# A graph-network kernel: the eq activation ahead of the eviction in the count stage, edge-weight loads on another queue in the last layer

## The diff under test

In the count stage ScalarE issues the `eq` activations that are due in a window ahead of that window's wait and eviction. In the last part the loads of the edge tiles move from ScalarE's queue to SyncE's, behind the chunk loads, together with the wait for the scatter. The last three turns come behind tiles 0, 1 and 2; before, the first of them stood in the loop over the chunks and the others behind tiles 0 and 2.

```diff
                 for w in range(NW):
+                    for b in due[w]:
+                        same(b)
                     act.wait_ge(win_r, w + 1)
                     nc.scalar.copy(A[:, :, cols(w)], ...).then_inc(win_out, 1)
-                    for b in due[w]:
-                        same(b)
...
+        weights = WT.rearrange("n o -> (n o)")
+        edge_rows = lambda j: weights[j * P * N:(j * P + 128) * N].rearrange("(p n) -> p n", n=N)
...
                     dense(ch)
+                sp.wait_ge(scat_sems[1], 16 * ET)
+                for j in range(T):
+                    if j >= RING:
+                        sp.wait_ge(w_used, j - RING + 1)
+                    sp.dma_start(wt[:, j % RING, :], edge_rows(j)).then_inc(w_in[j % RING], 16)
...
-                    if 3 <= i <= SC:
+                    if 3 <= i < SC:
                         turned(i - 3)
...
                 for j in range(JOINT):
                     tile(j)
-                    if j == 0:
-                        turned(SC - 2)
-                    if j == 2:
-                        turned(SC - 1)
+                    if j < 3:
+                        turned(SC - 3 + j)
...
                 act.wait_ge(dense_in, 64)
-                act.wait_ge(scat_sems[1], 16 * ET)
-                weights = WT.rearrange("n o -> (n o)")
-
-                def load(j):
-                    i = j % RING
-                    act.dma_start(wt[:, i, :], weights[...].rearrange("(p n) -> p n", n=N)).then_inc(w_in[i], 16)
...
                         nc.scalar.activation(y1[:, 0:w], PS[2][:, 0:w], ACT.Relu, bias=bl1[:, 0:1]).then_inc(a1, 1)
-                        if i <= RING:
-                            load(i - 1)
...
                 copy3(SC - 1)
-                for j in range(RING, T):
-                    act.wait_ge(w_used, j - RING + 1)
-                    load(j)
```

More of the change, by code:

```diff
@@ L1979, in _ @@
                 act.wait_ge(dense_in, 64)
-                act.wait_ge(scat_sems[1], 16 * ET)
-                weights = WT.rearrange("n o -> (n o)")
-                def load(j):
-                    i = j % RING
-                    act.dma_start(wt[:, i, :], weights[j * P * N:(j * P + 128) * N].rearrange("(p n) -> p n", n=N)).then_inc(w_in[i], 16)
                 def affine(ch):
```

## What the kernel has to compute

```python
edge_index = jnp.stack([src, dst])
h = jnp.maximum(_layernorm(x, axis=-1), 0.0)
x = x + _L0_gnn_ref(h, src, dst, L0_gnn_W, L0_gnn_a)          # attention over edges
...
x = x + _L1_gnn_ref(h, edge_index, L1_gnn_W, L1_gnn_b)        # 3 normalized convolutions
...
x = x + _L2_gnn_ref(h, edge_index, ...)                       # 5 gated steps, then 2 dense layers
...
row, col = (edge_index[0], edge_index[1])                     # L3
msgs = edge_weight[:, None] * x[row]
agg = jax.ops.segment_sum(msgs, col, num_segments=x.shape[0])
h = (agg + x) @ W1.T + b1 + agg * x @ W2.T + b2
out = jax.nn.leaky_relu(h, negative_slope=0.2)
```

## Where the time went without the edit

| What | Value |
|---|---|
| Median of 3 runs | 2334.31 us (2333.68 to 2341.23) |
| Profiled execution, its own time | 2335.8 us |
| Its span, first to last instruction | 2334.0 us |
| TensorE busy | 2162.4 us (93%) |
| VectorE busy | 998.0 us (43%) |
| ScalarE busy | 769.6 us (33%) |
| Mean granted TensorE clock | 0.959 |
| Granted clock, 110 to 265 us (count stage) | 1.00 |
| Granted clock, 285 to 408 us | 0.55 |
| Edge-tile loads, issue to landing | 7.5 us |

### One profiled run, no edit

How to read it: one execution, slowest core, us unless ns; L and a number is a source line. 1 busy time by engine, 2 the same in 40 slices (tenths; PEclk the granted TensorE clock), 3 DMA queues, 4 the chain that set the end, 5 groups by cost and what they waited for, 6 DMA issues and landing times.

```text
span 2334.0 us, 27747 instructions
## 1 busy us (share of the span) xinstructions
PE 2162.4 (93%) x9972; PEld 1194.9 (51%) x9973; DVE 998.0 (43%) x2800; ACT 769.6 (33%) x1417; POOL 667.6 (29%) x495
## 2 busy tenths in 40 slices
PE   5899788998799995998999999999999999999998
PEld 3444387555545553454445544565445554455545
DVE  8688889999744464341121111212121211112303
ACT  2677587989723332221111111111111111012300
POOL 3000000001144443433444343433444344441000
PEclk9999956999999997999999999999999999999999
DMA  6200091444311113233222322223222322126583
GB/s 179 79 8 8 12 304 46 152 154 172 142 10 1 28 23 98 45 72 69 27 38 42 74 34 45 36 44 81 23 36 44 77 31 36 18 29 186 209 329 134
DMA packets 185931, 185.25 MB, mean 79 GB/s; under 512 B 110527, under 2 KB 172819, under 8 KB 181854
## 3 DMA queue, kind: packets, MB, share of 16 engines
q1 hardware_dynamic: 119772, 136.69, 18.7%
q0 software_dynamic: 56752, 1.28, 7.3%
q10 hardware_dynamic: 9281, 45.63, 5.2%
HBM read 100.38 MB, written 83.17 MB: 79 GB/s over the span
## 4 chain that ended last, share of the span: by engine, by line
DMA 49%; PE 7%; issue 4%; DVE 0%; ACT 0%; ACTq 0%; DVEq 0%; POOLq 0%
DMA WT<-lists 48%; PE banks L1881 6%; PE banks L1839 1%; PE banks L1900 0%; DMA lists<-scatD 0%; PE banks L1848 0%; PE banks L1856 0%; PE banks L1864 0%; DVE big L2121 0%; DVE big L2114 0%; ACT big L2004 0%; ACT big L1990 0%; DVE big L2084 0%; DVE big L170 0%; DVE big L171 0%
## 5 line engine op out<-in xcount | busy, mean ns | idle before, releaser
L894 POOL DMA_INDIRECT WT<-lists x321 | 496.9, 1548 | 722.4 <-DMA WT<-lists 714.5
L1761 PE MATMUL banks<-big,room 125*128 125x500 f16 (+1 forms) x3150 | 608.1, 354 | 20.4 <-DMA room<-hnD 16.1
L1761 PEld LDWEIGHTS banks<-big,room 125*128 125x128 f16 x3150 | 306.9, 98 | 311.8 <-DMA room<-hnD 16.8
L1786 PE MATMUL banks<-aT,V 128*128 128x500 f32 (+1 forms) x756 | 296.5, 539 | 3.0 <-DVE HN L2063 3.0
L1786 PE MATMUL banks<-H,U 128*128 128x500 f32 (+1 forms) x732 | 292.5, 540 | 1.2 <-issue 1.2
L1786 PEld LDWEIGHTS banks<-aT,V 128*128 128x128 f32 x756 | 143.4, 190 | 144.7 <-issue 97.0
L2051 DVE SCALAR_TENSOR_TENSOR HN<-banks,bh,HN 128x500 f32<-128x500 f32 (+1 forms) x70 | 47.8, 683 | 371.0 <-ACT HN L1959 346.5
L1786 PEld LDWEIGHTS banks<-H,U 128*128 128x128 f32 x732 | 137.3, 190 | 126.3 <-issue 91.0
L1959 ACT ACTIVATE HN<-banks,bs 128x500 f32<-128x500 f32 (+1 forms) x70 | 44.3, 632 | 374.4 <-PE banks L1786 374.4
L1169 PE MATMUL banks<-room,work 125*128 125x500 f32 (+1 forms) x350 | 154.9, 555 | 9.8 <-ACT room L1094 6.4
L894 POOL DMA_INDIRECT WT<-work x70 | 108.8, 1555 | 142.3 <-DMA WT<-work 139.0
(11 more groups left out here) (308 smaller groups left out, 2434.8 us busy)
## 6 DMA issues: line engine op xcount, KB each, us to landing
big<-WT ACTq DMA_DIRECT2D x25, 1562.5 KB, 7.5
WT<-zero SPq DMA_DIRECT2D x39, 980.0 KB, 9.2
hTD<-HN SPq DMA_DIRECT2D x40, 250.0 KB, 2.2
hnD<-stg SPq DMA_DIRECT2D x32, 250.0 KB
room<-hnD SPq DMA_DIRECT2D x4, 2000.0 KB
H<-hTD SPq DMA_DIRECT2D x16, 500.0 KB, 4.9
work<-xhD SPq DMA_DIRECT2D x28, 250.0 KB
hTD<-HN SPq DMA_DIRECT2D x30, 187.5 KB, 2.2
```

What stands on the lines that cost most here:

```text
L894: nc.gpsimd.indirect_dma_start(out=WT, out_offset=bass.IndirectOffsetOnAxis(ap=lists[:, 0, t - first:t - first + 1], axis=0), in_=lists[:, ...
L1761: last = nc.tensor.matmul(SUMS[s % 2][half][:, 0:wid(ch)], rows_, A[:, j, cols(ch)], start=(j == 0 and part == 0), stop=(j == T - 1 and pa ...
L1786: last = nc.tensor.matmul(PS[bank][:, 0:w], wt_[:, kt, g:g + 128], v[:, kt, 0:w], start=(n == 0), stop=(n == len(terms) - 1))
```

## Timing with the edit

Faster: a run takes 0.87% less time than it did.

The changed kernel took 2314.62 us (2314.33 to 2318.70, 4 runs) against 2334.12 us: ratio 0.9913, 95% interval 0.9892 to 0.9935, or 19.5 us less. The span of the profiled execution fell from 2334.0 to 2312.7 us.

What follows compares the result with a forecast made beforehand. VectorE was taken to pace the count stage, losing time to TensorE, whose merge waits for eq; TensorE's matmuls bound the last layer. Gaining 16 us and losing about 0.3 us from 2334.12 us gave 2318 us, between 2311 and 2327.

Steps and rivals of the forecast that it cites:

- The count stage: Count stage: with eq ahead of the eviction, a window takes about 1.08 us for 1.20, 16 of 18 us back.
- Not all of it comes back: Count stage: some windows still run a little late, since TensorE's own work is near VectorE's; 16 of 18 us return.
- The forecast's danger: Count stage: eviction behind eq releases its bank late, each batch window loses 0.1 us more; about 2344 us, slower 0.03.
- Later stages shift with it: Stages behind the count stage: they start behind it and shift with it; no gain or loss of their own given.
- The last layer's term: Last layer: TensorE bound by its own matmuls; moved turn adds 0.4 us, scatter wait held it 0.15; about 0.3 lost.

## Looking back

### Why the prediction was right, and where it was not

**The count stage was right, and is the main cause.** The forecast was that the merge, waiting for a late eq, makes TensorE late for VectorE, and that the eq ahead of the eviction gives back 16 of about 18 us. The eq's lead took away all of the merge's wait (47.5 us in 110 to 265 us) and all of VectorE's (16.7 us), and the one-hots of the stage went from 190.6 to 173.3 us: 17.3 of the 19.5 us measured. With the merge only moved one window later and the eq left behind the eviction, both waits went as well and the stage took 175.8 us. So the cost was the wait itself.

**"Not all of it comes back" was too careful.** From the first eq to the last there are 139 windows, in 171.0 us before and 153.8 us after: 1.23 us a window became 1.11, where the forecast had 1.20 and 1.08. The saving of 0.12 us a window was right, but over 139 windows that makes about 17 us and not 16. The forecast kept some windows late because TensorE's own work is near VectorE's. None was late enough to count: VectorE's idle time in this stretch fell from 18.4 to 1.8 us. What is left is VectorE's own work, 1.09 us a window (152.0 us busy over 139 windows), which the forecast had read as about 1.05.

**The eviction did not suffer.** The forecast's danger was that evictions behind an eq free their banks late. The eq of 0.60 us runs under the window's own matmuls, and from 110 to 250 us TensorE never waited for an eviction.

**"Later stages shift with it" was too simple.** The 1850 us between the count stage and the dense layers hold no changed instruction, yet took 1854.6 us in the profile before and 1849.8 after; over eight profiled kernels they lay between those two. Part of it is the clock: the stretch of 25 us from the first matmul of the recurrent layers was granted 0.88 before, and the stretch of 24 us there 0.94 after; ahead of the dense layers, 10 us before were granted 0.84, and 9 us after 1.00. By these shares the clock makes about 3 of the 4.8 us, an estimate. Neither these 4.8 us nor the loss at tile 0 below was forecast. That they partly cancel was luck; the 3.3 us that are left are much of what the profiled span fell by beyond the forecast, 21.3 us against about 16.

**The last layer's term, "about 0.3 us lost", failed.** It added 0.4 us for the turn moved behind tile 0, took off 0.15 us of wait for the scatter, and put no fall of the clock into the sum. The turn was right, at about 0.3 us. The two other things were mis-sized.

First, the wait for the scatter. The forecast took its cost from one row, 0.15 us, as if it were fixed. It was the remainder of a race: GpSimd's scatter ended at 2142.45, 9.0 us after the dense layers began, and TensorE had 10.2 us of wide matmuls to do before it needed ScalarE. The profile before shows how near the race was: the chain of work that ended last ran through the scatter's DMAs for 48% of the span and through TensorE for 7%, and with the whole change through TensorE for 57%. In a run with the count part alone (the eq ahead of the eviction, the last layer as before) the scatter ended 14.1 us after the dense layers began. TensorE then stood still for 5.20 us, its next matmuls ran at a granted clock of 0.50, and the last part took 210.2 us. With the wait and loads on SyncE and the turns at their old places, on the same chip, it took 200.1 us. So there the last layer's part kept what the count stage had won: the ratio to the kernel before was 0.9940 without it and 0.9909 with it. That the wait did this, and not the loads' queue, is read from the trace, where ScalarE stood 12.87 us on the scatter and TensorE behind ScalarE. It is not shown by a run of its own, for with the whole change and only ScalarE's wait put back the scatter was early (2313.80 us). In the profile after, the wait at its old place would have cost an estimated 1.8 us: the last scatter was issued at 2114.27 and its DMA took 6.8 us (the median of the last two), so it ended near 2121.1; narrow matmuls come 1.37 us behind that (2142.45 to 2143.82 before), near 2122.4, and they came at 2120.64.

Second, the clock at tile 0. The part from the first dense matmul took 1.5 us longer after (202.1 against 200.6), because tile 0 ran at a granted clock of 0.76 and took 6.98 us where other tiles take 5.4. The fifth turn, moved out of the idle time, looks like the reason and is not. With the last layer's part alone (its loads and turns moved, the eq as before), the same 2.25 us of idle time came ahead of tile 0, and it took 5.42 us; with the whole change and ScalarE's wait put back, 2.23 us came ahead of it, and it took 5.42 us again. With the count part alone and the turn at its old place it took 7.12 us. What decides whether the clock falls after such a short idle time stays open. The Trainium skill, "TensorE: Matmul & The Clock Gate", Part 1, says that the monitor behind the clock runs freely and does not start with the kernel, so that the same kernel begins with more slow matmuls in one run and fewer in another. These tiles would fit that, but no kernel here was profiled twice to show it.

**The loads' queue was rightly left without weight.** With the count part, the loads on ScalarE and the wait behind the fourth chunk, the kernel took 2313.94 us and its last part 200.1 us, as with loads on SyncE and the turns at their old places. The Trainium skill, "Trainium Kernel Development and Optimization", Key Constraints, says that DMAs issued from SyncE, ScalarE and GpSimd all run on the same DMA engines, and that issuing from several engines saves only issue time; the two 200.1 us agree. The loads were expected to start near 2160 us; SyncE issued the first at 2135.92, and TensorE waited for none.

**What stays open.** The scatter is not late in every run. Its last DMA was issued 1.6 us behind the first dense matmul in the profile before and 3.7 behind it with the whole change. On one chip it was 5.4 us behind with the count part alone, 5.3 with the merge moved, 1.9 with the whole change and the turns at their old places, but 8.0 us ahead with the last layer's part alone. On another chip, in the two runs that moved ScalarE's wait, it was 16.0 and 20.5 us ahead. Why its chain of indirect DMAs takes more or less time is not known from these runs. That late scatters also make the spread of the kernel before, 2329 to 2349 us on one chip, was not traced.

### What to carry to other kernels

When an engine serves two consumers in program order, put first what is ready first: an activation whose input is done can run under the matmuls that the next eviction has to wait for. A consumer moved one step later does the same. And read a wait that ends 0.15 us late as a race: ask how far its two sides move between runs and after the change, and put the wait where its data is first needed.

### What was not expected of the hardware

The same idle time of TensorE, 2.25 us ahead of tile 0, left the clock at 1.00 in one kernel (5.42 us for the tile) and let it fall in another (0.76, 6.98 us). The serial scatter of 321 indirect DMAs had its last issue 3.7 us behind the first dense matmul in the profile after, and 16.0 us ahead of it in the run with ScalarE's wait put back.
